# Unit 2 and the high stages sooner on VectorE, values ahead of unit 1, whole products instead of strips

### Which function is being tuned?

```python
q_amp = softplus(x @ Wq_amp.T); q_phi = pi * tanh(x @ Wq_phi.T)      # k the same
q_amp = q_amp / sqrt(mean(q_amp**2, -1) + 1e-6)
scores = (q_amp*cos(q_phi) . k_amp*cos(k_phi) + q_amp*sin(q_phi) . k_amp*sin(k_phi)) / sqrt(8)
scores = scores * exp(score_log_scale)                               # per head
x = layernorm(x + softmax(causal(scores)) @ (x @ Wv.T) @ Wo.T)
h = butterfly(x @ W_exp + b_exp, up_weights)                          # 9 stages of 2x2 on 512
h = butterfly(gelu(h + up_bias), down_weights)
x = layernorm(x + h @ W_con + b_con + down_bias)
```

### What does the change do?

The order of VectorE's list: values of units 3, 2 and 0 are copied ahead of unit 1; the two high stages of the down matrix stand right behind the last values, ahead of the copies of the `up_lo` steps; unit 2 is made ahead of the copies of the `up_mid` steps, and each unit is normalised just before it is turned. On TensorE the steps `up_lo` move from slots 5 and 6 to 6 and 7, and `up_mid` from 8 and 9 to 14 and 15. After the scores of slots 1 and 2, eight and three products of zeros are put in. All strip products become whole ones.

```diff
-STEPS = ((("up_lo", 0), 5), (("up_lo", 1), 6), (("up_mid", 0), 8), (("up_mid", 1), 9),
+STEPS = ((("up_lo", 0), 6), (("up_lo", 1), 7), (("up_mid", 0), 14), (("up_mid", 1), 15),
+SLOT_WARM = {1: 8, 2: 3}
-            def by_strips(m, lhsT, rhs):
-
-                for c in range(STRIPS):
-                    rows = slice(32 * c, 32 * (c + 1))
-                    ins = pe.matmul(m[rows, :], lhsT[:, rows], rhs, start=True, stop=True)
-                return ins
+            def whole(m, lhsT, rhs):
+
+                return pe.matmul(m, lhsT, rhs, start=True, stop=True)
...
-                for c in range(STRIPS):
-                    rows = slice(32 * c, 32 * (c + 1))
-                    pe.matmul(m[rows, 0:D], xt[:, rows], ident[:, :], start=True, stop=False)
+                pe.matmul(m[:, 0:D], xt, ident[:, :], start=True, stop=False)
...
+                    if n in SLOT_WARM:
+                        pe.wait_ge(tanh_done, NU)
+                        keep_warm(ps_o[:, 1, :], SLOT_WARM[n])
...
-                dve.wait_ge(normed, u + 1)
+                dve.wait_ge(normed, UNIT_ORDER.index(u) + 1)
...
-            values(V_ORDER[0])
+            for u in V_ORDER[:3]:
+                values(u)
             normalise(1)
             half_angle(1)
             turn(1)
             split(1)
-            for u in V_ORDER[1:]:
+            for u in V_ORDER[3:]:
                 values(u)
-            for i in (0, 1):
-                take_up(("up_lo", i))
             dve.wait_ge(hi_coef_loaded, 16)
             dve.wait_ge(down_loaded, 16)
             for bit in (1, 0):
                 hi_stage(1, down_feat[:, :, :], bit, down_hi_done)
             for i in (0, 1):
-                take_up(("up_mid", i))
-            for u in (2, 3, 4):
-                normalise(u)
+                take_up(("up_lo", i))
+            normalise(2)
             half_angle(2)
             turn(2)
             split(2)
+            for i in (0, 1):
+                take_up(("up_mid", i))
+            normalise(4)
             half_angle(4)
             turn(4)
             split(4)
+            normalise(3)
             half_angle(3)
             turn(3)
             split(3)
```

More of the change, by code:

```diff
@@ L453, in step @@
                     for i in (0, 1):
-                        ins = by_strips(m[:, i * (D + 1):(i + 1) * (D + 1)], wide[:, 0, 2 * s[1] + i, :], up_feat[:, 2 * s[1] + i, :])
+                        ins = whole(m[:, i * (D + 1):(i + 1) * (D + 1)], wide[:, 0, 2 * s[1] + i, :], up_feat[:, 2 * s[1] + i, :])
                     full(s, ins)
@@ L459, in step @@
                     for i in (0, 1):
-                        ins = by_strips(m[:, i * P:(i + 1) * P], up_feat[:, 2 * s[1] + i, 0:D], ident[:, :])
+                        ins = whole(m[:, i * P:(i + 1) * P], up_feat[:, 2 * s[1] + i, 0:D], ident[:, :])
                     full(s, ins)
@@ L466, in step @@
                         pe.wait_ge(sums_taken, 1 + QT * t + blk // HALVES)
-                        ins = by_strips(m[:, blk * P:(blk + 1) * P], o_sb[:, t, blk * P:(blk + 1) * P], ident[:, :])
+                        ins = whole(m[:, blk * P:(blk + 1) * P], o_sb[:, t, blk * P:(blk + 1) * P], ident[:, :])
                     full(s, ins)
@@ L470, in step @@
                     taken(("o_turn", s[1]))
-                    full(s, by_strips(fill(s)[:, 0:P], attn[:, s[1], :], ident[:, :]))
+                    full(s, whole(fill(s)[:, 0:P], attn[:, s[1], :], ident[:, :]))
                 elif k == "wo":
@@ L477, in step @@
                     taken(("attn_turn", s[1]))
[L478 to L481, removed]
+                    full(s, pe.matmul(m[:, 0:D], attnT[:, q], wo_sb[:, :], start=False, stop=True))
                 elif k == "x1_turn":
                     taken(("wo", s[1]))
-                    full(s, by_strips(fill(s)[:, 0:P], x1[:, s[1], :], ident[:, :]))
+                    full(s, whole(fill(s)[:, 0:P], x1[:, s[1], :], ident[:, :]))
                 elif k == "y":
@@ L589, in down_mid @@
                 for b in range(HB):
-                    by_strips(down_banks(0, b), mid_wide[:, 1, b, :], down_feat[:, b, :]).then_inc(down_mid_made, 1)
+                    whole(down_banks(0, b), mid_wide[:, 1, b, :], down_feat[:, b, :]).then_inc(down_mid_made, 1)
             def down_lo():
@@ L595, in down_lo @@
                     pe.wait_ge(down_mid_taken, 1 + b // 2)
-                    by_strips(down_banks(1, b), lo_wide[:, 1, b, :], down_feat[:, b, :]).then_inc(down_lo_made, 1)
+                    whole(down_banks(1, b), lo_wide[:, 1, b, :], down_feat[:, b, :]).then_inc(down_lo_made, 1)
             def finish():
```

### What does the profiler show before the change?

The page is one execution under the profiler, slowest core; times in us unless marked ns, Lnnn a source line. Parts: engine busy times, 40 slices in busy tenths (PEclk is TensorE's granted clock), DMA queues, the critical chain, the costliest instruction groups (busy, mean ns, idle before and its releaser), DMA issues.

```text
span 95.7 us, 3619 instructions; the slowest of 8 cores (92.4 to 95.7 us)
## 1 busy us (share of the span) xinstructions
PE 76.8 (80%) x1303; PEld 46.6 (49%) x1304; DVE 57.1 (60%) x139; ACT 58.6 (61%) x90; POOL 49.1 (51%) x112
## 2 busy tenths in 40 slices
PE   2987899999934999999994399999599884969800
PEld 1651356799712255634430123556367663846700
DVE  4698883899999004998999999261124130323430
ACT  0066879999987346889996085897065971420400
POOL 4998999787978879780007024255236400020220
PEclk9999999999995559999999555999999999999996
DMA  0869419207405755200027536410000000000011
GB/s 6 250 162 246 153 26 301 77 19 208 119 26 153 207 80 157 62 0 0 0 71 207 140 89 176 113 47 10 0 10 7 0 7 0 7 0 0 10 36 39
DMA packets 8487, 7.71 MB, mean 81 GB/s; under 512 B 1678, under 2 KB 7184, under 8 KB 8464
## 3 DMA queue, kind: packets, MB, share of 16 engines
q1 hardware_dynamic: 7596, 7.25, 28.2%
q10 hardware_dynamic: 868, 0.17, 0.9%
HBM read 3.58 MB, written 0.29 MB: 40 GB/s over the span
## 4 chain that ended last, share of the span: by engine, by line
PE 43%; DVE 17%; issue 15%; DMA 11%; SPq 5%; ACT 4%; DVEq 1%; POOLq 1%; ACTq 0%
PE ps_o L551 16%; DMA xT_sb<-xT 8%; PE ps_s L519 8%; PE ps_m L403 6%; DVE down_feat L1011 3%; DMA kq_words<-parts 3%; SPq L364 2%; SPq L322 2%; DVE v_ext L991 2%; DVE first_parts L976 2%; DVE up_feat L1069 1%; ACT L772 1%; DVE amp L949 1%; PE ps_s L403 1%; DVE half L955 1%
## 5 line engine op out<-in xcount | busy, mean ns | idle before, releaser
L735 ACT ACTIVATE prob<-ps_s 128x960 f32<-128x960 f32 (+11 forms) x42 | 34.6, 862 | 15.0 <-PE ps_s L519 9.4
L551 PE MATMUL ps_o<-prob,v_ext 128*9 128x256 f32 (+15 forms) x512 | 25.9, 303 | 0.3 <-issue 0.2
L901 POOL TENSOR_TENSOR prob<-prob,edge_keep 128x64 f32<-128x64 f32 (+5 forms) x20 | 10.5, 523 | 22.2 <-ACT prob L735 22.1
L519 PE MATMUL ps_s<-kq_words 64*128 64x256 f16 (+15 forms) x256 | 16.3, 236 | 4.9 <-DMA kq_words<-parts 2.9
L519 PEld LDWEIGHTS ps_s<-kq_words 64*128 64x128 f16 x256 | 7.0, 97 | 18.7 <-issue 18.7
L551 PEld LDWEIGHTS ps_o<-prob,v_ext 128*9 128x9 f32 x512 | 8.6, 90 | 6.3 <-issue 3.0
L891 POOL TENSOR_TENSOR rstd<-lnv,minus_half 128x1 f32<-128x1 f32 x4 | 2.2, 554 | 14.6 <-DVE lnv L1048 14.6
L396 PE MATMUL ps_s<-xT_sb,w_sb 128*128 128x512 f32 (+1 forms) x12 | 5.1, 536 | 1.1 <-DMA xT_sb<-xT 1.1
L754 ACT ACTIVATE hidT<-ps_s,up_bias_sb 128x128 f32<-128x128 f32 x8 | 2.3, 367 | 5.3 <-PE ps_s L615 4.2
L1069 DVE COPY up_feat<-ps_m 128x258 f32<-128x258 f32 x4 | 1.7, 426 | 6.3 <-PE ps_m L403 5.9
L425 PE MATMUL ps_m<-zeros 128*128 128x256 bf16 x18 | 3.7, 396 | 1.9 <-DVE zeros L1094 1.9
(11 more groups left out here) (150 smaller groups left out, 158.9 us busy)
## 6 DMA issues: line engine op xcount, KB each, us to landing
kq_words<-parts SPq DMA_DIRECT2D x18, 128.0 KB, 2.4
xT_sb<-xT SPq DMA_DIRECT2D x4, 256.0 KB, 5.3
kq_words<-first_parts SPq DMA_DIRECT2D x6, 128.0 KB, 2.7
lo_sb<-lo_coef SPq DMA_DIRECT2D x2, 256.0 KB, 4.9
rms_wide<-rms_rows SPq DMA_DIRECT2D x4, 128.0 KB
kq_words<-parts SPq DMA_DIRECT2D x6, 64.0 KB, 2.1
up_feat<-up_x SPq DMA_DIRECT2D x1, 258.0 KB, 3.0
down_feat<-down_x SPq DMA_DIRECT2D x1, 256.0 KB, 3.6
```

The costliest lines, as they stand in the source:

```text
L519: ins = pe.matmul(ps_s[:, 2 * s + b, i * w:(i + 1) * w], kq[rows, sl.first + i, keys], kq[rows, sl.first + i, EDGE * kt:NQ], start=(i == 0 ...
L551: ins = pe.matmul(ps_o[32 * j:32 * j + VW, blk // HALVES, at + a:at + NQ], v_ext[:, sl.kt, h, :], prob[:, sl.n % NPROB, h % 2, col:col + s ...
L735: ins = act.activation(prob[:, sl.n % NPROB, :, 0:n], ps_s[:, 2 * s:2 * s + 2, 0:n], ACT.Exp, scale=DOWN)
L901: pool.tensor_tensor(edge, edge, edge_keep[:, None, None, :].broadcast_to([P, 2, sl.used, EDGE]), ALU.mult).then_inc(edges_cut, 1)
```

### How long did it take before?

| | |
|---|---|
| median of 3 runs | 97.99 us (97.58 to 98.78) |
| the profiled execution's own time | 97.33 us |
| its span, slowest core (core 4) | 95.7 us |
| spans of the 8 cores | 95.6, 95.5, 93.5, 92.4, 95.7, 93.4, 94.5, 94.6 us |
| granted TensorE clock, mean, core by core | 0.937, 0.926, 0.961, 0.957, 0.919, 0.945, 0.940, 0.953 |
| busy on core 4 | PE 80%, DVE 60%, ACT 61%, POOL 51% |
| chain that ended last, by engine | PE 43%, DVE 17%, issue 15%, DMA 11%, SPq 5%, ACT 4% |

### What happened to the run time?

The edit saved 4.3% of the run time.

The time falls from 97.78 us (median of 4 runs, 96.60 to 98.78) to 93.37 us (median of 4, 92.77 to 96.08). The ratio is 0.957, 95% interval 0.944 to 0.969: 3 to 6% faster. (One kernel further down, the last but one, has no ratio, because three of its four runs were disturbed ones with slower cores at a lower clock.) The profiled execution took 92.77 us; its spans are 90.7, 88.7, 88.0, 89.9, 90.2, 89.5, 89.0 and 88.7 us, core by core, with a mean granted clock of 0.963 to 0.993.

What follows compares the result with a forecast made beforehand. Two late VectorE deliveries were taken to bound TensorE: values at slot 0 (1.04 us) and unit 2's parts at slot 24 (2.88 us). 5.8 + 1.3 = 7.1, less 0.3: 97.99 - 6.8 = 91.2 us, range 89.0 to 94.0.

Steps and rivals of the forecast that it cites:

- The high stages fill VectorE's 5 us of idling and unit 2 is ready at 42.5 us: VectorE, idle 5.00 us until the first up_lo product: unit 2's last parts at about 42.5 instead of 49.7.
- Values ahead of unit 1 save 1.0 us, and slot 24 starts at 48.4, 5.8 us sooner: TensorE at slots 0 and 24: wait for values gone (1.0 us), slot 24 near 48.4 instead of 54.16.
- The products of zeros make every core keep its clock, and this is part of the gain: First attention slots: zeros fill the gap, so every core does as core 2, which kept its clock.
- The danger that the forecast named: Slots 8 to 24 at half clock, some 0.5 us more each, 8 us: time 100; slower given 0.02.
- Without a wait ahead of it the second stretch at half clock goes: TensorE behind slot 24's wait: the half-clock stretch, about 7 us, mostly goes, saving another 1 to 1.5 us.
- Whole products are neutral within half a microsecond: TensorE: whole products stream as many columns as strips four abreast, so they are neutral within half a microsecond.
- 5.8, 1.3 and a loss of 0.3: Terms in us: slot 24 sooner 5.8, second half-clock stretch mostly gone 1.3, new small waits 0.3 off.

Runs made afterwards that it cites:

- the last but one: The changed kernel with GpSimd's edge products from slot 25 instead of 21 and strip products instead of whole ones: 94.01 us (91.21 to 94.58), without a ratio.

### Why was the prediction right in the whole and wrong in four steps?

The main cause of the gain is VectorE's order, which delivers unit 2's keys sooner, together with fewer instructions for TensorE. (A slot is one tile of 128 keys with some pairs of heads; a unit is the stretch of keys that VectorE makes at a time.) Slot 24, the first that needs unit 2's keys, begins at 50.2 us in the middle of the cores instead of 54.2. With the old order put back, and all else as changed, it began at 53.6 and the kernel took 95.0 us instead of 93.4. Whole products alone took the kernel before down by 1.4% (0.7 to 2.2%). Forecast were 91.2 us with a range of 89.0 to 94.0; measured were 93.4. The direction and the range held, and 4.4 us of the 6.8 came.

- *The high stages fill VectorE's 5 us of idling and unit 2 is ready at 42.5 us.* Right: its last parts ended at 43.2 us on core 4, against 49.7 before, and no core waits for unit 2 any more.
- *Values ahead of unit 1 save 1.0 us, and slot 24 starts at 48.4, 5.8 us sooner.* Wrong in size: 50.2, which is 4.0 us sooner. The two copies of values moved the wait. Slot 0 now waits until VectorE has normalised unit 1 out of the bank that slot 0 writes (0.3 to 1.0 us on five cores), and unit 1's keys, placed later, hold slot 8, the first that needs them, on five cores (0.4 to 1.4 us). The second wait is the one that counts: the three cores without it began slot 24 at 48.7 to 49.4 us, near the forecast, and the five with it at 50.1 to 50.9. Both were to be read beforehand: `scores` waits for `normed` 2 at slot 0, and unit 1 had its slack only while the slots ahead of it were slow.
- *The products of zeros make every core keep its clock, and this is part of the gain.* The clock was kept up to slot 24, but with the zeros left out the kernel took 92.15 us, no more than with them. Three of eight cores then fell to half clock for 3 to 4 us, in slots that had time to spare. The danger that the forecast named, half clock all through slots 8 to 24, came on no core either way.
- *Without a wait ahead of it the second stretch at half clock goes.* Wrong on four of eight cores, and the costliest miss. No wait for keys was left, but slots now reach GpSimd's first edge product (the masking of a tile's first 16 queries) while VectorE makes unit 3 back to back. On five cores that product took 2.6 to 3.1 us instead of the 0.4 to 0.8 of the other three, and TensorE stood for 1.7 to 2.2 us. On three of the five its clock fell to half during this wait or within 1.6 us behind it; a fourth core fell at 59.5 us without such a wait. The three with both ended last, after 89.9 to 90.7 us; the two with the wait alone after 88.7 and 89.5, the two with neither after 88.0 and 89.0. With the edge products begun four slots later the kernel took 89.97 us and all cores kept their clock until the last microseconds. So this new wait with what follows it costs 3.4 us, more than the 2.2 us by which the forecast was too low. The forecast had asked only for the engines that were late before, not for those that a faster TensorE would meet sooner.
- *Whole products are neutral within half a microsecond.* Wrong, by 1.4 us to the good. A whole product even takes longer on TensorE (at full clock two took 0.71 us where strips, four products of 32 rows each, took 0.62), but strips need four times the instructions, and TensorE stood for 0.2 to 1.7 us at a time, 1.3 to 3.3 us in sum on a core, with nothing in the profile to hold it, always at steps of 256 instructions. Such waits are called "issue" in the chain of before. On core 4 they were 3.1 of its 14.5 us of "issue"; most of the rest are short pauses of other engines. The forecast passed over them.

Two of these sizes, 3.4 us lost and 1.4 us won, leave 2.0 of the 2.2 us, but the sum does not close that neatly, and that the forecast came this near is in part luck: the 1.8 us by which slot 24 was later than forecast stand beside them. The edge products begun later show it. There slot 24 came 4.2 us sooner than before in the middle of the cores, the way from slot 24 to the end took 37.5 us instead of 40.2, and the slowest core lay 0.4 us above the middle one instead of 1.2. That makes 7.7 us, nearly the 7.9 measured. The forecast had reckoned with 5.8, 1.3 and a loss of 0.3.

What is shown of the long product is that VectorE and GpSimd slow each other there and that moving it heals the wait. Whether it is held goes mostly by the moment at which it begins. Three kernels have the new order and begin these products at slot 21 (the change, the change with strips, the change without zeros), which is 24 cores. On the 12 where the product began 0.59 to 0.86 us after unit 3's first product into `rect`, it was held every time (2.5 to 2.7 us). On the 12 where it began sooner it was held twice (3.1 and 3.2 us) and took 0.4 to 0.8 us ten times. Why the moment decides is open; no run here set it alone. In the kernel before no edge product began from 0.5 us ahead of that start to 3.1 us behind it, and none took more than 1.02 us.

### What carries over to other kernels?

When a late delivery is moved forward, list what each engine will be doing at the new time of every later meeting, above all a small product on GpSimd that TensorE waits for and that can begin inside a burst of VectorE's; here it paid to leave the first of them to TensorE and begin behind the burst. Look at which engine the "issue" of the chain belongs to: where it is TensorE's, among long rows of tiny products, fewer and larger ones can win although each is busy longer. And before keeping the clock up by extra work, ask whether the stretch at half clock stands ahead of a wait that takes the time back.

### What did the runs show of the hardware?

- One GpSimd product of 128x64 took 2.60 to 3.14 us on five cores; on three no edge product took more than 0.93, beside the same VectorE operations. Where it was quick, those took 0.81, 1.00 and 1.48 us instead of 0.68, 0.75 and 1.28. The held ones all ended 3.3 us after the start of unit 3's first product into `rect`, behind VectorE's last product into `parts`.
- TensorE can stand with nothing in the profile to hold it. With 1303 products these waits were 0.2 to 1.7 us, with 1098 at most 0.5, with the 1106 of the later edge products up to 0.7, and with 1087 (whole products alone) there was none of 0.2 us. They stand at steps of 256 of TensorE's products and weight loads.
- The granted clock fell to half (0.50, which is 1.2 of 2.4 GHz) behind thin stretches only on some cores: without the zeros on three of eight near 29 us, and behind GpSimd's long product on three of five.
